# A spline layer's clamp as add and minimum, one square moved from ScalarE to GpSimd, and a new order in ScalarE and VectorE

### Which function is being tuned?

```python
def b_splines(x, grid, k):                      # k = 3, 12 evenly spaced knots, so 8 bases
    x = x[..., None]
    bases = ((x >= grid[:-1]) & (x < grid[1:])).astype(x.dtype)
    for j in range(1, k + 1):
        left = (x - grid[:-(j + 1)]) / (grid[j:-1] - grid[:-(j + 1)])
        right = (grid[j + 1:] - x) / (grid[j + 1:] - grid[1:-j])
        bases = left * bases[..., :-1] + right * bases[..., 1:]
    return bases

def kan_layer(x, grid, w_base, w_spline):
    base = jax.nn.silu(x) @ w_base.T
    bases = b_splines(x, grid, K)
    spline = jnp.einsum('nig,oig->no', bases, w_spline)
    return base + spline
...
h = kan_layer(xf, grid, w1_base, w1_spline)     # 128 -> 512 features
out = kan_layer(h, grid, w2_base, w2_spline)    # 512 -> 128 features
```

### Which lines change?

GpSimd's clamp of the distance, with a spacing `s` of the knots, was `min(d, 2s) - 2s` and is now `min(d + (-2s), 0)`; `kn[:, 7:8]` holds -2s and `kn[:, 1:2]` 2s. In the second half of a tile GpSimd squares the clamped distance, where ScalarE did. In a pair ScalarE now does the absolute value of `near` ahead of the square into `P_BANK`. VectorE now does the two products of the second function ahead of the end of the first one.

```diff
-                    nc.gpsimd.tensor_scalar(neg[:, h], dist, kn[:, 1:2], kn[:, 1:2], ALU.min, ALU.subtract).then_inc(s_neg, 1)
+                    nc.gpsimd.tensor_scalar(neg[:, h], dist, kn[:, 7:8], 0.0, ALU.add, ALU.min).then_inc(s_neg, 1)
...
+                    if h == 1:
+                        if n > 0:
+
+                            pool.wait_ge(s_bas, HALF * at - HALF - 1)
+                        pool.wait_ge(s_neg, at + 1)
+                        nc.gpsimd.tensor_tensor(cube[:, h], neg[:, h], neg[:, h], ALU.mult).then_inc(s_nsq, 1)
                     pool.wait_ge(s_nsq, at + 1)
                     nc.gpsimd.tensor_tensor(cube[:, h], cube[:, h], neg[:, h], ALU.mult).then_inc(s_cube, 1)
...
                 else:
                     act.wait_ge(s_bas, HALF * at + 1)
-                nc.scalar.activation(ps[:, P_BANK, :], neg[:, h, j, :], ACT.Square, bias=kn[:, 1:2], scale=2.0)\
-                    .then_inc(s_psq, 1)
-
                 knot = HALF * h + 2 * j + 3
                 act.wait_ge(s_near, GB * at + j + 1)
                 nc.scalar.activation(ps[:, S_BANK[j], :], near[:, h, j, :], ACT.Abs, bias=neg_knots[:, knot:knot + 1])\
                     .then_inc(s_peak, 1)
+                act.wait_ge(s_neg, at + 1)
+                nc.scalar.activation(ps[:, P_BANK, :], neg[:, h, j, :], ACT.Square, bias=kn[:, 1:2], scale=2.0)\
+                    .then_inc(s_psq, 1)
...
-                    outer_square(n, h)
+                    if h == 0:
+                        outer_square(n, h)
...
                         nc.vector.scalar_tensor_tensor(ps[:, P_BANK, :], neg[:, h, j, :], kn[:, 0:1], ps[:, P_BANK, :],
                                                        ALU.add, ALU.mult).then_inc(s_inner, 1)
+                        a = ps[:, S_BANK[j], :]
+                        dve.wait_ge(s_ssq, 2 * (GB * at + j + 1))
+                        nc.vector.scalar_tensor_tensor(outer[:, h, j, :], a, kn[:, 1:2], outer[:, h, j, :],
+                                                       ALU.subtract, ALU.mult).then_inc(s_prod, 1)
+                        nc.vector.scalar_tensor_tensor(a, a, kn[:, 0:1], inner[:, h, j, :], ALU.subtract, ALU.mult)\
+                            .then_inc(s_prod, 1)
+
                         if j == 0:
                             dve.wait_ge(s_cube, at + 1)
                         dve.wait_ge(s_inner, GB * at + j + 1)
                         o = slot(n, HALF * h + 2 * j + 1)
                         nc.vector.scalar_tensor_tensor(o, ps[:, P_BANK, :], 0.0, cube[:, h, j, :], ALU.min, ALU.subtract)\
                             .then_inc(s_bas, 1)
-
-                        a = ps[:, S_BANK[j], :]
-                        dve.wait_ge(s_ssq, 2 * (GB * at + j + 1))
-                        nc.vector.scalar_tensor_tensor(outer[:, h, j, :], a, kn[:, 1:2], outer[:, h, j, :],
-                                                       ALU.subtract, ALU.mult).then_inc(s_prod, 1)
-                        nc.vector.scalar_tensor_tensor(a, a, kn[:, 0:1], inner[:, h, j, :], ALU.subtract, ALU.mult)\
-                            .then_inc(s_prod, 1)
                         dve.wait_ge(s_prod, 2 * (GB * at + j + 1))
```

### What does the profiler show before the change?

One profiled execution on the slowest core, in us unless ns is written; L12 is line 12 of the kernel. 1 busy time (PEld: TensorE's weight loads), 2 busy tenths in 40 slices (PEclk: granted clock), 3 DMA queues, 4 the chain that ended last, 5 costly groups with the idle time before them and its releaser, 6 DMA issues.

```text
span 544.3 us, 4349 instructions
## 1 busy us (share of the span) xinstructions
PE 423.8 (78%) x1036; PEld 193.1 (35%) x1036; DVE 393.0 (72%) x649; ACT 380.7 (70%) x634; POOL 338.3 (62%) x206
## 2 busy tenths in 40 slices
PE   3999975989957863408999999995797299767665
PEld 3334552645714321103444444441342144221211
DVE  4999968533366667877556777787687876787876
ACT  2572365263658877878747878787878788888782
POOL 9000021133288688787937888988688887888880
PEclk9999988897885995857999999997799599778887
DMA  8300000000000000000000000000000000000000
GB/s 328 165 2 0 0 0 2 0 0 1 0 1 2 0 0 1 0 0 1 1 0 1 0 0 0 21 1 1 0 0 1 19 0 1 0 0 0 20 0 20
DMA packets 3206, 7.98 MB, mean 15 GB/s; under 512 B 368, under 2 KB 2672, under 8 KB 2928
## 3 DMA queue, kind: packets, MB, share of 16 engines
q1 hardware_dynamic: 2608, 7.08, 3.3%
q10 hardware_dynamic: 576, 0.66, 0.5%
HBM read 6.69 MB, written 1.05 MB: 14 GB/s over the span
## 4 chain that ended last, share of the span: by engine, by line
ACT 35%; POOL 28%; PE 25%; DVE 6%; issue 4%; DMA 1%; SPq 0%; ACTq 0%; DVEq 0%; POOLq 0%
POOL arena L421 26%; ACT arena L619 8%; ACT arena L624 7%; PE ps L1004 6%; PE ps L807 4%; ACT ps L642 4%; ACT arena L646 4%; ACT ps L637 4%; ACT arena L645 3%; PE ps L789 3%; PE ps L918 2%; ACT arena L656 2%; PE ps L818 1%; DMA x<-in_x 1%; ACT arena L701 1%
## 5 line engine op out<-in xcount | busy, mean ns | idle before, releaser
L421 POOL TENSOR_SCALAR arena<-arena,kn 128x1024 f32<-128x1024 f32 x40 | 151.0, 3776 | 71.5 <-ACT arena L619 71.5
L1047 PE MATMUL ps<-arena,w 128*128 128x512 f32 (+1 forms) x288 | 148.0, 662 | 41.3 <-DVE arena L1347 16.7
L1004 PE MATMUL ps<-arena,w 128*128 (+1 forms) x216 | 97.7, 615 | 30.1 <-ACT arena L708 23.2
L1047 PEld LDWEIGHTS ps<-arena,w 128*128 128x128 f32 x288 | 56.3, 207 | 131.9 <-issue 81.8
L427 POOL TENSOR_TENSOR arena<-arena 128x1024 f32<-128x1024 f32 x40 | 94.2, 2354 | 0.0
L1330 DVE SCALAR_TENSOR_TENSOR ps<-arena,kn,ps 128x512 f32<-128x512 f32 x80 | 60.3, 754 | 44.3 <-ACT ps L637 43.7
L624 ACT ACTIVATE arena<-arena 128x1024 f32<-128x1024 f32 x40 | 42.3, 1057 | 59.4 <-POOL arena L421 59.4
L1336 DVE SCALAR_TENSOR_TENSOR arena<-ps,arena 128x512 f32 (+1 forms) x80 | 55.3, 692 | 28.4 <-DVE ps L1330 12.1
L1004 PEld LDWEIGHTS ps<-arena,w 128*128 128x128 f32 x216 | 42.6, 198 | 85.8 <-issue 61.8
L1341 DVE SCALAR_TENSOR_TENSOR arena<-ps,kn,arena 128x512 f32<-128x512 f32 x80 | 60.0, 749 | 15.7 <-ACT arena L646 14.7
L1347 DVE SCALAR_TENSOR_TENSOR arena<-ps,arena 128x512 f32 (+1 forms) x80 | 55.4, 692 | 8.3 <-DVE ps L1343 0.5
(11 more groups left out here) (177 smaller groups left out, 446.9 us busy)
## 6 DMA issues: line engine op xcount, KB each, us to landing
w<-in_w SPq DMA_DIRECT2D x2, 2304.0 KB, 13.5
x<-in_x SPq DMA_DIRECT2D x4, 256.0 KB, 5.1
out<-t SPq DMA_DIRECT2D x4, 256.0 KB, 2.2
arena<-in_wa ACTq DMA_DIRECT2D x1, 288.0 KB, 4.4
arena<-in_wb SPq DMA_DIRECT2D x1, 256.0 KB, 6.0
consts<-in_consts ACTq DMA_DIRECT2D x1, 192.0 KB, 3.4
arena<-in_consts ACTq DMA_DIRECT2D x1, 136.0 KB, 5.6
vecs<-in_vecs ACTq DMA_DIRECT2D x1, 28.0 KB, 4.6
```

The costliest lines, as they stand in the source:

```text
L421: nc.gpsimd.tensor_scalar(neg[:, h], dist, kn[:, 1:2], kn[:, 1:2], ALU.min, ALU.subtract).then_inc(s_neg, 1)
L1004: ins = nc.tensor.matmul(ps[:, m, :], w1[:, k, m * P:(m + 1) * P], operand(n, k), start=(k == 0), stop=(k == SLOTS - 1))
L1047: ins = nc.tensor.matmul(out_bank(c), w2[:, m, k, :], operand(n0 + m, k), start=(m == 0 and k == 0), stop=(m == MT - 1 and k == SLOTS - 1))
```

### How fast was the old version?

| | |
|---|---|
| time, median of 3 runs | 544.89 us (544.25 to 545.64) |
| the profiled execution's own time | 546.12 us |
| its span in the profile | 544.3 us |
| busy, share of the span | TensorE 78%, VectorE 72%, ScalarE 70%, GpSimd 62% |
| granted TensorE clock, mean | 0.879 |
| chain that ended last, by engine | ScalarE 35%, GpSimd 28%, TensorE 25%, VectorE 6% |
| chain that ended last, L421 (GpSimd's clamp of the distance) | 26% |
| VectorE L1330 idle before it | 44.3 us, 43.7 of it for ScalarE L637 |

### What was expected?

The prediction took VectorE's late bank release, four pairs per tile, as the new bound: 18.3 us against 17.86, +7 us over some 18 tiles, less about 2 us from copies, giving 550 us, range 543 to 561.

### Did it help?

Change in run time: +1.5%.

The changed kernel takes 553.49 us (552.73 to 554.03, 4 runs) against 545.26 us of the kernel before in the same comparison: 1.0151 times as long, 95% interval 1.0128 to 1.0174, a loss of 8.2 us. The profiled execution has a span of 552.0 us against 544.3, so the two traces hold 7.7 us of it.

A forecast was written before the change was run, and what follows sets the result against it.

The forecast's parts named there:

- the direction: Whole kernel: slower, chance 0.69, against 0.17 for faster and 0.14 for within 0.3%.
- the function pairs of ScalarE and VectorE would stop overlapping: VectorE's new order releases the inner polynomial's bank after ScalarE's last square of the pair: about 4.57 us per pair.
- 0.1 us for ScalarE's reordering within a pair: ScalarE's new order inside a pair: saves 0.1 us, already counted in the 4.57 us per pair.
- the new GpSimd clamp, add and minimum, at 1.5 to 2.3 us: GpSimd's clamp of 1024 elements: 1.5 to 2.3 us instead of 3.78, alone freeing about 4 us per tile.
- the alternative for a clamp that stays slow: Clamp stays 3.78 us: GpSimd's second half grows to 10 us, next square about 1 us later per tile, near 563 us.
- tile of 18.3 us against 17.86: Four pairs of about 4.57 us make a tile 18.3 us, against 17.86 before the change.
- Over some 18 tiles: The longer tile counted over some 18 tiles: +7 us for the kernel.
- The sum itself: Whole kernel: +7 us from some 18 tiles, about 2 us given back by the copies, giving 550 us.
- ScalarE's copies of the hidden layer give back about 2 us: Copies of the hidden layer, partly hidden in a ScalarE gap before the change, give back about 2 us.

### Why was the prediction right, and which of its steps failed?

The main cause of the loss is VectorE's new order. The polynomial's PSUM bank (`P_BANK`), which ScalarE fills and VectorE reads, is released only after two products that wait for ScalarE's last square of the same pair, and ScalarE may not start the next pair before the release, so on the ring of waits the two engines take turns. With this order alone the kernel before went from 545.7 to 556.6 us; with this order alone taken back, the changed kernel went from 553.5 to 542.8 us. So the direction and the mechanism were forecast rightly, but one price was wrong, and the nearness of 550 us to the measured 553.5 is in part luck.

- The prediction said that the function pairs of ScalarE and VectorE would stop overlapping and cost 4.57 us each. That was right: the trace of the changed kernel has 4.56, and ScalarE waits 65.6 us in all for the release instead of 6.4. It also took off 0.1 us for ScalarE's reordering within a pair. With VectorE's order alone, without that reordering, a pair took 4.68 us, so the 0.1 us is there too.
- The prediction priced the new GpSimd clamp, add and minimum, at 1.5 to 2.3 us. That was wrong, and it is the step that failed. It takes 3.70 us against 3.78. I had set it beside the minimum-and-maximum clamp of 512 elements, 0.76 us, as if the engine's time went by elements alone. The same 1024 elements as minimum and maximum took 1.11 us. The Trainium skill, in "GPSIMD Engine Reference", section "Engine selection", calls one-input operations roughly line-rate; the trace disagrees for this one, which at 3.70 us is longer than the two-input product of the same size, 2.36 us.
- As the alternative for a clamp that stays slow, the prediction gave about 1 us more per tile and 563 us. The mechanism was right and the size was not. GpSimd's work for the second half of a tile is 9.5 us, runs straight into the next clamp, and makes the tile 18.49 us, where the pairs alone would make it 18.24: 0.25 us, not 1. I had this work at 10 us, with the square of one buffer priced as a two-buffer product (2.36 us; it took 1.90). Putting the square back on ScalarE took 3.9 us off, to 549.6.
- The prediction's tile of 18.3 us against 17.86 was near: 18.49. But in the changed kernel it is GpSimd's loop that sets it, not the pairs: with VectorE's old order put back the tile was still 18.45 us. That run gained its 10.7 us elsewhere, by the traces about 3 us ahead of the 13 tiles told of next (and 1 us ahead of everything changed), 3.4 us in copies that ScalarE now makes while it would wait, and 3.4 us at the end.
- "Over some 18 tiles" was too many. TensorE has a stretch of 72 matmuls, up to 281 us, that both kernels wait for, and its end hardly moves: the first clamp behind it starts at 283.28 us against 283.72. The 13 tiles behind it count, for about 8 us. The sum itself has a slip as well: 18 tiles at 0.44 us are 7.9 us, not 7, and 13 at 0.44 are 5.7.
- The prediction said that ScalarE's copies of the hidden layer give back about 2 us. That was right in kind; they gave back about 3.
- The end of the kernel was not in the sum, and it costs 3.3 us. After the last clamp mostly pairs are left, which take 4.56 us each in turns, and the last two functions now reach TensorE together. The timeline of the changed kernel (start us, us, engine, line, count, idle before):

```profile
545.18 3.34 PE L1054 MATMUL ps<-arena,w 128*128 128x512 f32 x4 [2.57 <-DVE arena L1350]
548.55 0.69 DVE L1370 TENSOR_TENSOR t<-ps,t 128x512 f32<-128x512 f32 x1 [2.83 <-PE ps L1054]
```

and of the kernel before:

```profile
539.65 1.13 PE L1047 MATMUL ps<-arena,w 128*128 128x512 f32 x2 [1.04 <-DVE arena L1347]
540.81 0.69 DVE L1363 TENSOR_TENSOR t<-ps,t 128x512 f32<-128x512 f32 x1 [1.22 <-PE ps L1047]
```

Four matmuls stand between the last function and the last addition where two did, and they take 0.84 us each instead of 0.56: the mean granted clock is 0.58 of 2.4 GHz from 545 to 549 us, so mostly the lower level of 1.2 GHz, where it was 1.00 in the last matmuls of before. TensorE had idled 2.57 us ahead of them; but it had idled as long ahead of the four matmuls at 540.62 us, which ran at 1.00 in 1.98 us together, so what lowered the clock stays open. With VectorE's order alone the last four matmuls took 1.98 us, and the end was 2.4 us longer than before instead of 3.3; no lower clock had a part in those.

- The forecast of 550 us against 553.5 thus rests on errors that partly cancel: more tiles than count, against a slow clamp and the end, both left out. A kernel with a cheap clamp was measured too: with the clamp as minimum and maximum (1.11 us, other values) and all the rest of the change, it took 543.7 us, 6 us below the forecast, with pairs of 4.56 us. Its first clamp behind the 72 matmuls starts 7.4 us sooner than in the kernel before, a gain of the cheap clamp that the sum had left out.

The other parts are small in time, but not for the same reason. The clamp alone gained 2 us (542.9). Clamp, moved square and ScalarE's order together, without VectorE's order, stood at 542.8 us: the square made GpSimd's loop 18.45 us per tile, longer than before, but ScalarE's slack then hid the copies of the hidden layer. So a tile longer by 0.6 us was no slower kernel there. ScalarE's order was not run by itself.

### What carries over to other kernels?

When two engines hand a buffer back and forth, write down which operation releases it and what that operation stands behind in its engine's order; an operation moved ahead of the release adds not only its own time but everything that it waits for. The new order took away small waits inside VectorE (28.4 us in all ahead of the releasing operation became 5.4) and cost the overlap of whole pairs. Price a GpSimd operation from a row of the same operation, not of the same shape. And when the chain of waits runs through one engine, look for a second loop of nearly the same length: here 18.49 and 18.24 us per tile. Taking away the one on the chain (the square back on ScalarE) gave 3.9 us. Taking away the other (VectorE's old order) left the tile as it was and still gave 10.7 us: ahead of those tiles, in the copies and at the end.

### What did the runs show of the hardware?

GpSimd's time for 1024 float32 elements in each partition went by the kind of operation: 1.11 us for minimum and maximum with one column and one constant, 1.90 us for a product of a buffer with itself, 2.36 us for a product of two buffers, 3.70 us for add and minimum, 3.78 us for minimum and subtract with one column twice. Add and minimum also had one column and one constant, so between 1.11 and 3.70 us only the operations differ. Replacing 3.70 by 1.11 us, at the price of other values, was worth 55.6 us with VectorE's old order (542.8 to 487.2), and only 9.8 us with its new order (553.5 to 543.7).
